# Two graph layers on one core: the stage between them in 17 parts, and layer 1's first gathers ahead of the gather of y_hat

**Profile.** The page is one execution under the profiler, slowest core; times in us unless marked ns, Lnnn a source line. Parts: engine busy times, 40 slices in busy tenths (PEclk is TensorE's granted clock), DMA queues, the critical chain, the costliest instruction groups (busy, mean ns, idle before and its releaser), DMA issues.

```text
span 10077.9 us, 23149 instructions
## 1 busy us (share of the span) xinstructions
PE 330.2 (3%) x1742; PEld 160.4 (2%) x1742; DVE 4168.6 (41%) x2842; ACT 1216.6 (12%) x1761; POOL 7244.4 (72%) x6953
## 2 busy tenths in 40 slices
PE   0000000000000000000362000000000000000000
PEld 0000000000000000000121000000000000000000
DVE  5411111111110011111344767776767776777763
ACT  0010000000000000000353111111111111111110
POOL 6677777777777777777434777777777777777775
PEclk9999999999999999999986555555555555555555
DMA  3321111111111111111597555555555555555552
GB/s 79 105 53 38 38 38 38 38 38 38 36 31 38 38 38 38 38 38 37 200 373 263 162 157 155 154 157 157 157 157 153 155 157 157 157 154 155 157 157 69
DMA packets 393422, 1107.28 MB, mean 110 GB/s; under 512 B 165302, under 2 KB 220963, under 8 KB 372788
## 3 DMA queue, kind: packets, MB, share of 16 engines
q0 software_dynamic: 278496, 630.37, 25.7%
q1 hardware_dynamic: 114899, 476.66, 12.7%
HBM read 694.80 MB, written 410.60 MB: 110 GB/s over the span
## 4 chain that ended last, share of the span: by engine, by line
POOL 64%; issue 26%; DMA 4%; DVE 3%; another core or an unknown queue 1%; PE 0%; ACT 0%; POOLq 0%; SPq 0%; DVEq 0%; ACTq 0%
POOL arena L547 63%; DMA layer_rows<-arena 3%; DVE ps L901 1%; POOL dst_score_at_starts L581 1%; DVE dst_score_of_edge L924 0%; DVE ps L1100 0%; PE ps L798 0%; PE ps L799 0%; DVE weights_then_products L1097 0%; DVE arena L1039 0%; ACT arena L661 0%; DMA last_dst_of_block<-dst_float 0%; DMA attention_weights<-in_L_gnn_attn_w 0%; DVE arena L983 0%
## 5 line engine op out<-in xcount | busy, mean ns | idle before, releaser
L547 POOL DMA_INDIRECT arena<-layer_rows,edge_row_index x6448 | 6749.6, 1047 | 2257.0 <-issue 2204.8
L971 DVE TENSOR_TENSOR arena<-arena,ps 128x62 f32<-128x62 f32 x52 | 13.9, 267 | 3421.7 <-DMA arena<-layer_rows,edge_row_index 3421.7
L1100 DVE TENSOR_REDUCE ps<-weights_then_products 128x992 f32<-128x7936 f32 x104 | 1403.1, 13491 | 3.6
L1097 DVE TENSOR_TENSOR weights_then_products<-arena,ps 128x7936 f32<-128x7936 f32 x104 | 875.8, 8421 | 38.2 <-issue 25.0
L653 ACT ACTIVATE ps<-arena 128x62 f32<-128x62 f32 x52 | 11.8, 226 | 3552.0 <-issue 3413.2
L1082 DVE TENSOR_TENSOR_SCAN ps<-arena,ps 128x1024 f32<-128x1024 f32 x104 | 238.7, 2296 | 445.3 <-ACT arena L737 421.1
L721 ACT ACTIVATE arena<-same_dst_as_before 128x992 f32 (+1 forms) x104 | 108.9, 1047 | 2514.4 <-issue 2245.9
L1089 DVE TENSOR_TENSOR h_nodes<-arena,ps 128x248 f32<-128x248 f32 x104 | 42.9, 412 | 808.5 <-DMA arena<-layer_rows,edge_row_index 677.9
L612 POOL DMA_INDIRECT y_hat_at_starts<-aggregate_nodes,start_index x98 | 99.0, 1010 | 308.2 <-ACT aggregate_nodes L704 192.5
L1058 DVE COPY arena<-ps 128x512 f32<-128x512 f32 (+1 forms) x294 | 162.0, 597 | 271.3 <-SPq L482 179.4
L661 ACT ACTIVATE arena<-arena 128x2046 f32<-128x2046 f32 x52 | 198.6, 3820 | 340.9 <-issue 177.3
(11 more groups left out here) (190 smaller groups left out, 1958.0 us busy)
## 6 DMA issues: line engine op xcount, KB each, us to landing
layer_rows<-arena SPq DMA_DIRECT2D x98, 1804.0 KB
arena<-layer_rows,edge_row_index POOLq DMA_INDIRECT x6448
layer_scans<-arena SPq DMA_DIRECT2D x104, 992.0 KB
layer_scans<-arena SPq DMA_DIRECT2D x52, 1054.0 KB
y_hat_at_starts<-weights_then_products SPq DMA_DIRECT2D x52, 992.0 KB
arena<-y_hat_at_starts SPq DMA_DIRECT2D x104, 496.0 KB
layer_rows<-aggregate_nodes SPq DMA_DIRECT2D x1, 1666.0 KB, 5.5
edge_row_index<-row_of_edge SPq DMA_DIRECT2D x104, 15.5 KB
```

The costliest lines, as they stand in the source:

```text
L547: pool.indirect_dma_start(tile, None, table, bass.IndirectOffsetOnAxis(ap=index, axis=0)) \
L1097: v.tensor_tensor(prod, rows[:, :, 0:M1].rearrange("p k (a c) -> p k a c", c=D), spread(aw, [P, K1, R8, D]), ALU.mult).then_inc(s_g1_free, 1)
L1100: done(v.tensor_reduce(by_edge(msp), prod.rearrange("p k a c -> p k c a"), AX.X, ALU.add))
```

**Old kernel.**

| what | value |
|---|---|
| time, median of 3 | 10080.07 us (10079.92 to 10080.38) |
| profiled execution, its own time | 10079.15 us |
| its span | 10077.9 us |
| busy share: POOL, DVE, ACT, PE | 72%, 41%, 12%, 3% |
| chain that ended last: POOL, issue, DMA, DVE | 64%, 26%, 4%, 3% |
| layer 1's gathers L547, x6448 (layer 0's among them) | 6749.6 us, 1047 ns each |
| one of the column gathers (L547) early in the stage | 0.94 us, and 0.30 us of issue before the next |
| table stores L474 | x98, 1804.0 KB each |
| the first column's matmuls, on TensorE from 4908.91, to the next column's transposition | 4914.48 |

**Task.**

```python
def reference(x, src, dst, etype, attn_w, weight, w_comp, self_w, A1_w, A1_b, A2_w, A2_b, rel_emb):
    h = maximum(layernorm(x), 0)
    e = leaky((h @ attn_w[:32])[src] + (h @ attn_w[32:])[dst])          # layer 0: attention over edges
    alpha = softmax of e over the edges of one dst
    x = x + segment_sum(h[src] * alpha, dst)
    h = maximum(layernorm(x), 0)                                        # between the layers
    msg = h[src] @ (w_comp[etype] . weight)                             # layer 1: a matrix for each relation
    x_hat, y_hat = h[src] @ A1_w.T + A1_b, h[dst] @ A2_w.T + A2_b + rel_emb[etype]
    a = tanh(relu(sum(x_hat * y_hat) / sqrt(32)))
    nei = segment_sum(a * msg, dst)
    return x + relu(where(in_degree > 0, nei + h[src[last edge of dst]] @ self_w, 0))
```

**Patch.** The groups of `finish` and `root` become 17 parts of 4, then fifteen times 6, then 4 columns (`ready`), and the column loop gets as many parts, whose borders lie one column ahead (`cols`). Group 0 alone is finished ahead of the column loop; three columns follow; then groups 1 and 2, and from there each part begins with the finishing of the group after its own. Layer 1's first two gather groups are taken out of GpSimd's loop; the wait for y_hat's store, and the gather of `ylast` from it, stand between the two. VectorE releases those gathers ahead of its wait for `ylast`.

```diff
-        s_agg0 = [sem(f"s_agg0_{i}") for i in range(J // JQ)]
+        s_agg0 = [sem(f"s_agg0_{i}") for i in range(-(-(J - TB - 1) // (2 * TB)) + 1)]
...
-        SEG = -(-J // CHUNKS // TB) * TB
-        SEGS = [SEG] * (CHUNKS - 1) + [J - SEG * (CHUNKS - 1)]
+        STEP = 2 * TB
+        ready = [0] + list(range(TB + 1, J - 1, STEP)) + [J]
+        PARTS = len(ready) - 1
+        part_of = [q for q in range(PARTS) for _ in range(ready[q], ready[q + 1])]
+        cols = [0] + [r - 1 for r in ready[1:-1]] + [J]
...
             # GpSimd
-            pool.wait_ge(s_yhat_d, 16)
-            gather(ylast[:, :], yhat_d, first_u[:, 0:1], s_yinit)
             pool.wait_ge(s_tb_free, J + TB - 1)
-            with pool.Fori(0, PAIRS1) as it:
+            for b in range(2):
+                pool.wait_ge(s_idx1[b], 16)
+                pool.wait_ge(s_g1_free, b + 1)
+                for k in range(K1):
+                    gather(g1[:, b, k, :], table_d, idx[:, b, k:k + 1], s_g1[b])
+                if b == 0:
+                    pool.wait_ge(s_yhat_d, 16)
+                    gather(ylast[:, :], yhat_d, first_u[:, 0:1], s_yinit)
+            with pool.Fori(1, PAIRS1) as it:
...
             # TensorE
-            for c in range(CHUNKS):
-                pe.wait_ge(s_h1, min(c + 2, CHUNKS))
+            for c in range(PARTS):
+                pe.wait_ge(s_h1, c + 1)
...
             # VectorE; ScalarE the same with root
             finish(0)
-            finish(1)
...
-            for c in range(CHUNKS):
-                if 1 <= c < CHUNKS - 1:
+            for c in range(PARTS):
+                if c == 1:
+                    finish(1)
+                if 1 <= c < PARTS - 1:
                     finish(c + 1)
-                with v.Fori(0, SEGS[c] // TB) as it:
+                count = cols[c + 1] - cols[c]
+                with v.Fori(0, count // TB) as it:
                     for u in range(TB):
-                        slot(SEG * c + TB * it + u, u)
+                        slot(cols[c] + TB * it + u, u)
...
+            v.memset(one[:, 15:16], 0.0).then_inc(s_g1_free, 2)
             v.wait_ge(s_yinit, 16)
-            v.memset(av, 0.0).then_inc(s_g1_free, 2)
             v.memset(contx[:, :, 0:1], 0.0).then_inc(s_yl, 1)
```

More of the change, by code:

```diff
@@ L214, in build @@
         hT = take([TB, P], bf16)
-        xc = zeros[:, 0:JQ * D].rearrange("p (j c) -> p j c", c=D)
-        sq = zeros[:, JQ * D:2 * JQ * D].rearrange("p (j c) -> p j c", c=D)
+        centered = zeros[:, 0:JQ * D].rearrange("p (j c) -> p j c", c=D)
+        squares = zeros[:, JQ * D:2 * JQ * D].rearrange("p (j c) -> p j c", c=D)
         place_at[0] = 0
@@ L337, in build @@
         s_out_d = sem("s_out_d")
-        SEG = -(-J // CHUNKS // TB) * TB
-        SEGS = [SEG] * (CHUNKS - 1) + [J - SEG * (CHUNKS - 1)]
-        assert all(SEG * (c + 1) < JQ * (c + 2) for c in range(CHUNKS - 1))
+        STEP = 2 * TB
[3 more added lines that the diff above has]
+        cols = [0] + [r - 1 for r in ready[1:-1]] + [J]
+        assert all(c % TB == 0 for c in cols[:-1]) and max(b - a for a, b in zip(ready, ready[1:])) <= JQ
         AHEAD = 2 * JQ
@@ L604, in _ @@
             for j in range(AHEAD):
-                gather(agg[:, j, :], r0_d, last[:, j:j + 1], s_agg0[j // JQ])
+                gather(agg[:, j, :], r0_d, last[:, j:j + 1], s_agg0[part_of[j]])
             pool.wait_ge(s_zero1_d, 16 * GROUPS)
@@ L609, in _ @@
                 for i in range(j + AHEAD, min(j + AHEAD + 1, J)):
-                    gather(agg[:, i, :], r0_d, last[:, i:i + 1], s_agg0[i // JQ])
+                    gather(agg[:, i, :], r0_d, last[:, i:i + 1], s_agg0[part_of[i]])
                 pool.wait_ge(s_ev_act, 6 * j + 12)
@@ L673, in root @@
             def root(c):
-                at = slice(c * JQ, (c + 1) * JQ)
+                at = slice(ready[c], ready[c + 1])
                 act.wait_ge(s_sqrt_in, 3 + c)
@@ L678, in _ @@
             root(0)
-            root(1)
             act.sem_inc(s_ev_act, 6)
@@ L705, in slot @@
                                ACT.Copy).then_inc(s_ev_act, 1)
-            for c in range(CHUNKS):
-                if 1 <= c < CHUNKS - 1:
+            for c in range(PARTS):
+                if c == 1:
+                    root(1)
+                if 1 <= c < PARTS - 1:
                     root(c + 1)
-                with act.Fori(0, SEGS[c] // TB) as it:
+                count = cols[c + 1] - cols[c]
+                with act.Fori(0, count // TB) as it:
                     for u in range(TB):
-                        slot(SEG * c + TB * it + u, u)
-                for u in range(SEGS[c] % TB):
-                    slot(SEG * c + SEGS[c] // TB * TB + u, u)
+                        slot(cols[c] + TB * it + u, u)
+                for u in range(count % TB):
+                    slot(cols[c] + count // TB * TB + u, u)
             def relation(b, turn):
@@ L795, in slot @@
                         pe.wait_ge(s_ev_dve, 3 * n + q // 2 + 1)
[L796 to L799, removed]
+                    wide = min(PB, SLOTS - q * PB) * D
+                    at = slice(q * 512, q * 512 + wide)
+                    nc.tensor.matmul(ps[:, q, 0:wide], hT[:, b, 0:P], wa[:, at], start=True, stop=False)
+                    nc.tensor.matmul(ps[:, q, 0:wide], hT[:, b, P:2 * P], wb[:, at], start=False, stop=True) \
                         .then_inc(s_pbank, 1)
@@ L806, in slot @@
                     .then_inc(s_pnode, 1)
-            for c in range(CHUNKS):
-                pe.wait_ge(s_h1, min(c + 2, CHUNKS))
-                with pe.Fori(0, SEGS[c] // TB) as it:
+            for c in range(PARTS):
+                pe.wait_ge(s_h1, c + 1)
+                count = cols[c + 1] - cols[c]
+                with pe.Fori(0, count // TB) as it:
                     for u in range(TB):
-                        slot(SEG * c + TB * it + u, u)
-                for u in range(SEGS[c] % TB):
-                    slot(SEG * c + SEGS[c] // TB * TB + u, u)
+                        slot(cols[c] + TB * it + u, u)
+                for u in range(count % TB):
+                    slot(cols[c] + count // TB * TB + u, u)
             pe.wait_ge(s_cin, 2)
@@ L1026, in finish @@
             def finish(q):
-                at, wide = slice(q * JQ, (q + 1) * JQ), [P, JQ, D]
-                v.wait_ge(s_agg0[q], 16 * JQ)
+                at, count = slice(ready[q], ready[q + 1]), ready[q + 1] - ready[q]
+                wide = [P, count, D]
+                xc, sq = centered[:, 0:count, :], squares[:, 0:count, :]
+                v.wait_ge(s_agg0[q], 16 * count)
                 done(v.reciprocal(small[:, at], agg[:, at, D]))
@@ L1033, in finish, with place @@
                 done(v.tensor_tensor(xt[:, at, :], xt[:, at, :], sq, ALU.add))
-                done(layer_norm(at, JQ, xc, sq, h[:, at, :]))
+                done(layer_norm(at, count, xc, sq, h[:, at, :]))
                 blocks8 = hsp[:, at, :].rearrange("p j (a c) -> p j a c", c=D)
-                def place(first, count, part):
-                    return v.tensor_copy(blocks8[:, :, first:first + count, :],
-                                         part.unsqueeze(2).to_broadcast([P, JQ, count, D]))
+                def place(first, copies, part):
+                    return v.tensor_copy(blocks8[:, :, first:first + copies, :],
+                                         part.unsqueeze(2).to_broadcast([P, count, copies, D]))
                 done(place(0, 3, h[:, at, :]))
```

**Outcome.** Change in run time: -0.42%.

The kernel after takes 10038.74 us (median of 5, 10035.08 to 10039.13), the kernel before 10079.92 us (5 runs, 10079.43 to 10080.38). The ratio is 0.9958 with a 95% interval from 0.9948 to 0.9969: 41 us faster. The forecast was 10,015 us, 65 us faster.

What follows compares the result with a forecast made beforehand. Between the layers the table's stores, 1804 KB for each of 98 columns, were taken as the bound. Savings of 35, 27 and 6 us sum to 68 us, less a little for sixteen extra starts: 10,015 us, between 10,002 and 10,042.

Steps and rivals of the forecast that it cites:

- the flow: Between the layers: the table's stores are no longer interrupted by VectorE's five later groups, 35 us saved.
- the start: Beginning of the table stage: first store near 4880, three columns, a pause, steady flow from about 4902; 27 us saved.
- VectorE's 6.2 us for a group: Between the layers: finishing a group of 6 columns on VectorE was estimated at 6.6 us.
- The end of the stage: After the last table stores: layer 1's gathers no longer wait behind the store and gather of y_hat, 6 us saved.
- VectorE did start layer 1 late: Layer 1: VectorE begins later, but GpSimd's gathers bound that stage, so the delay is absorbed, at no cost.
- The rival that did not bite: Column loop: TensorE restarts at its lower clock every part, 40 us each, about 10,210 us; chance of slower 0.02.

**Why the prediction had the direction and the flow right, and missed the start.**

**What made the kernel faster: the table's stores no longer wait for VectorE between groups.** From the 4th to the 98th table store the kernel took 468.4 us before (4926.83 to 5395.26) and 437.4 us after (4922.96 to 5360.38): 31.0 of the 41 us. The prediction had 35 us for it. In the middle of the stage (4930 to 5340) TensorE waited for a group of VectorE five times before, 66.1 us in all, and not once after. It is the lead that does it, and not the size of the groups: with 17 parts but each group of 6 finished right ahead of its own part, the kernel took 10072.6 us at a DMA share of 0.91, nearly the time of before, and 475.1 us between those two stores; with groups of 12 and the lead it took 10040.3 us at 0.99. VectorE's 6.2 us for a group (4908.46 to 4914.63) were forecast as 6.6 us.

**The step that failed: the start.** The prediction had the first store near 4880, three columns there and a steady flow from about 4902, and priced this at 27 us. The first store came at 4886.6, but the second at 4907.9 and the fourth, where the flow begins, at 4923.0; before, the fourth was at 4926.8. So the start was worth 3.9 us on the clock of the span, and 6.3 us counted from the stage's first column gather (65.8 us before, 59.5 after), which in this execution came 2.4 us later, at 4863.4.

The reason is a collision that the change made possible. GpSimd begins the stage with 28 column gathers, 1.25 us apart. Before, VectorE needed 14 and then 28 of them, and the first column began after the run. In the change VectorE needs only four to begin, and the first columns fall into the middle of the run. There TensorE's signals for finished banks reach VectorE and ScalarE some 4 to 5 us apart, though by the records the matmuls of the second column's six banks were issued by 4884. Only the run's length was changed to show it: with 16 gathers in it the gap between the first two stores was 3.2 us and the time 10020.9 us; with 28, 21.3 us and 10038.7 us; with 42, 38.8 us and 10055.6 us. With 28, but the first columns held until the run was over, the gap was 3.5 us and the time 10043.6 us. So the gap is not TensorE's cold start nor the code's first pass. With the run of 16 the whole change comes to 10020.9 us, 6 us from the forecast of 10,015, and the fourth store comes 44.1 us after the stage's first gather, so that the start is worth 21.7 us. Of the 24 us that were missing, 15 by the traces and 18 by the medians are this one term.

That it is the run is shown; what in the run holds the signals back stays open: GpSimd's own work on each gather, or the packets that it sends, 32 for each gather in the trace. The matmuls' ends are modelled in the profile, so it is not shown either whether the matmuls or only their signals were late. The recorded times of the signals speak for the signals: the third column's first four banks, whose last matmuls are recorded at 4891.56, 4895.86, 4899.92 and 4904.92, were signalled within 0.13 us of each other, at 4906.71 to 4906.84. Every timed execution here carried a trace, so whether the recording takes part in the delay is open too.

VectorE's own work can be left out, as it was busy for 1.4 of the 16 us from 4890 to 4906. The Trainium skill's "GPSIMD Engine Reference", section 1 (Specifications), says that GpSimd's SBUF interfaces are shared with VectorE, with contention when VectorE's instruction runs in a two-port mode or reads two SBUF inputs. The trace of the kernel before agrees on GpSimd's side: beside VectorE's first group (4879.81 to 4889.58) five gathers took 1.05 to 1.40 us instead of 0.94. On VectorE's side it shows none: sums of two inputs over 128x448 elements took 0.62 us during the run (at 4880.95) and 0.63 us long after it (at 5205.69).

**The end of the stage was priced right.** Layer 1's first gathers in front of the gather of y_hat start 8.8 us after the last table store instead of 16.3 us. The prediction had 6 us; 7.5 us less 1.25 us for the gather that now stands behind them is 6.3 us. With the old order put back, the step was 15.9 us and the span of the traced execution 5.9 us longer, while the medians, 10040.8 and 10038.7 us, lie closer than the runs scatter: the 6 us are read from the traces, and the times do not confirm their size. VectorE did start layer 1 late, at 5410.6, 41 us after the first gather, and this was absorbed: the kernel after is 41.0 us ahead of the kernel before at the gather behind that of y_hat, and 41.0 us at layer 1's last gather.

**The sum.** 6.3 us at the start, 31.0 in the flow and 6.3 at the end are 43.6 us; less the 2.4 us by which this execution came later out of layer 0, 41.2 us, beside a difference of the spans of 40.4 us. The stage's first gather came between 4858.1 and 4863.5 us in the traces of all the kernels here, so some 5 us between single runs belong to layer 0 and not to any edit.

**The rival that did not bite.** The prediction's way to be slower was TensorE at its lower clock in every part, which would then take 40 us. It took 27.9 us (six of the 94 columns in 437.4 us). The clock does fall to the lower of its two levels for some us in most parts: the mean of the granted clock over the middle is 0.88 (0.90 before), and the mean matmul of 512 columns went from 377 to 402 ns. The Trainium skill's "TensorE: Matmul & The Clock Gate", Part 1, puts it that "the default state is throttled, and activity releases the throttle"; the trace agrees, as the granted clock fell from 1.00 to 0.50 at about 4888, after TensorE's waits from 4884 on. In the middle it cost nothing, since the stores at a DMA share of 0.99 set the pace. At the start it cost a little: the fourth column was computed at 0.50 until about 4919, and from 4918 to 4922 the DMA share was 0.01.

**What to carry to other kernels.**

Where a pipeline stalls at the borders of its parts, look first at whether the next part's preparation can run one part early: here that was worth 31 us, and a finer cut without it nothing. An estimate that moves work earlier must ask what else is running at the new place, as the price of an operation was read where its neighbours were silent. And a small number that was tuned for the old order, as the 28 gathers ahead, is to be tried again after the order has changed: 16 was worth another 18 us.

**What was unexpected of the hardware.**

During a run of GpSimd's indirect gathers, 1.25 us apart and at only some 14 GB/s, TensorE's signals that a PSUM bank is finished came 4 to 5 us apart, while outside such runs a whole column of six banks passes in 2.93 us. It began some 6 us after TensorE's first matmuls and outlasted GpSimd's last gather (4901.24) by some 4 us: the stage's second store lagged the first by 3.2, 21.3 and 38.8 us for runs of 16, 28 and 42 gathers, close to 1.4 us for each further gather (35.6 us for 26). With the first columns begun only after the run, the lag was 3.5 us.
